# Attention scores copied, split and masked in two-bank steps instead of one-bank steps

## The chip, the cores and the metric

The kernel runs on one core of a Trainium2 chip. The metric is the device time of one execution in microseconds. A core has TensorE (PE; its weight loads, which overlap the matmuls, are listed as PEld), VectorE (DVE), ScalarE (ACT), GpSimd (POOL) and SyncE (SP, here the issuer of most DMAs). The engines run side by side, each in its own order, and are tied together by semaphores alone. TensorE writes to PSUM, in banks of 512 f32 columns per partition.

## What is computed

A block of a transformer on x of 8 batches x 1024 tokens x 512 features: `x = x + attention(layernorm(x))`, then `x = x + ffn(layernorm(x))`. The attention is linear and causal, with 16 heads of 32 features, relu features plus 1e-06, and a running sum of keys times values:

```python
qkv = (x @ qkv_w.T + qkv_b).reshape(b, l, 3, NUM_HEADS, HEAD_DIM)
q = jax.nn.relu(q) + FEATURE_EPS;  k = jax.nn.relu(k) + FEATURE_EPS
kv = jnp.cumsum(jnp.einsum('bhld,bhle->bhlde', k, v), axis=2)
num = jnp.einsum('bhld,bhlde->bhle', q, kv)
den = jnp.maximum(jnp.einsum('bhld,bhld->bhl', q, jnp.cumsum(k, axis=2))[..., None], DEN_EPS)
out = num / den        # then @ out_w.T + out_b
```

The ffn is one int8 matmul: the normalised x is divided by its largest absolute value over 127, rounded, multiplied with int8 weights and scaled back.

## The kernel before

The work has two stages. Attention takes the span up to about 1175 us, the ffn the rest. The change touches the attention alone.

The unit of the attention is a chunk of 128 tokens: 8 chunks to a batch, 64 in all. Two chunks are a pair (`GROUP`), and the projections of the next pair are made while a pair is worked on. An even chunk opens a pair, an odd one closes it. The loop over batches is written out for the first and the last batch and is a hardware loop for the six between. Within a chunk every engine has its order written out by hand (the `body` functions), and f32 accuracy is kept by splitting operands into a high and a low part and multiplying three times.

A causal chunk has two contributions. What earlier chunks bring comes from a state of keys times values (L509). What the chunk itself brings comes from scores, 128 keys x 128 queries for each of 16 heads, of which the half above the diagonal is set to zero. The scores go this way, in four groups r = 0 to 3 of four heads, each one PSUM bank of 512 columns; there are two banks, `sc[:, r % 2]`:

- TensorE `scores` (L448): 4 matmuls fill bank r % 2. Before group r it waits until the low part of group r - 2, the last reader of this bank, is done (semaphore `sc_low`).
- ScalarE `copy_scores` (L654) copies the bank into `am_hi`, rounded to f16.
- VectorE `split_scores` (L822) writes the rest, score minus `am_hi`, into `am_lo`, and increments `sc_low`.
- GpSimd (L374 to L382) zeroes the half above the diagonal in place, one `affine_select` of 512 columns for `am_hi` and one for `am_lo`.
- TensorE `outputs` (L493) waits for all four groups of masks (semaphore `masked`) and multiplies them with the values.

TensorE's order in a chunk: transposes of a later x, scores 0 and 1, transposes of the last chunk's attention, one or two projections, scores 2 and 3, the output projection of the last chunk (`project_out`, L476) with projections of the next pair around it, key transposes (L484, which wait for the residual, since both use the bank `misc`), the outputs in two halves, and key-value products for the state in two halves (`keys_values`, L522; the second half waits until VectorE has added the first to the state, L887).

VectorE's order: low part of the transposed x (L800), low parts of scores 0 and 1, of the attention (L830), two `qk_lo` subtractions (L816 or L819, both operands in SBUF), in odd chunks the values of the next pair (L806), low parts of scores 2 and 3, in odd chunks the moments of a layer norm (L765 to L771) and more values, then the residual (L837, after `project_out`), in even chunks two more `qk_lo`, in odd ones the rest of the layer norm (L778 to L793; L780 and L782 are products of two columns), then the moments of the finished x in even chunks, the normalisation of the outputs (L858 to L870), and the state (L887).

GpSimd's order: the masks, a bias addition (L344), and then in even chunks four additions of a small constant to q (L357), in odd ones the low parts of two blocks of values (L364). ScalarE has the copies between its other splits and features. The stacked score operands are moved by SyncE's DMAs.

Of the kernel before, what the change touches and what calls it, by code (L numbers as in the profile page):

```python
# [7 lines left out]
ALU = mybir.AluOpType  # L8
# [9 lines left out]
P = 128  # L18
# [11 lines left out]
def build(nc, x, qkv_wt, qkv_b, qk_b, out_wt, out_b, ffn_wt, ffn_scale, ffn_bias, out):  # L30
# [45 lines left out]
    with ExitStack() as top:  # L76
# [95 lines left out]
        with ExitStack() as one:  # L172
# [20 lines left out]
            v1 = buf(one, "v1", [P, 2, GROUP, HEADS, VW])  # L193
            v_hi = buf(one, "v_hi", [P, 2, GROUP, HEADS, VW], F16)
            v_lo = buf(one, "v_lo", [P, 2, GROUP, HEADS, VW], F16)
            am_hi = buf(one, "am_hi", [P, 4, HG, CHUNK], F16)
            am_lo = buf(one, "am_lo", [P, 4, HG, CHUNK], F16)
            qk_hi = buf(one, "qk_hi", [P, QK, GT], F16)
            qk_lo = buf(one, "qk_lo", [P, QK, GT], F16)

# [130 lines left out]
            @block.gpsimd  # L331
            def _(pool):
                pool.memset(ident[:, :], 0.0).then_inc(pool_consts, 1)
                pool.memset(state[:, :, :, :], 0.0).then_inc(pool_consts, 1)
                pool.memset(v1[:, :, :, :, :], 1.0).then_inc(pool_consts, 1)
                pool.memset(ones_bf[:, :], 1.0).then_inc(pool_consts, 1)
                pool.wait_ge(pool_consts, 4)
                pool.affine_select(out=ident[:, :], in_=ident[:, :], compare_op=ALU.not_equal, fill=1.0,
                                   base=0, pattern=[[-1, P]], channel_multiplier=1).then_inc(pool_consts, 1)

                def add_bias(b, c):

                    pool.wait_ge(xn_ready, upto(b, c))
                    pool.tensor_tensor(xs[:, c % CB, :], xs[:, c % CB, :], o_bias[:, :], ALU.add).then_inc(xb_ready, 1)  # L344

                pool.wait_ge(consts_loaded[3], 16)
                pool.tensor_tensor(squares[0:1, 2, :], bias_row, bias_row, ALU.mult).then_inc(bias_squared, 1)
                pool.wait_ge(consts_loaded[2], 16)
                for c in range(GROUP):
                    add_bias(0, c)  # L350

                def add_eps(b, g):

                    for i in range(HG):
# [12 lines left out]
                for c in range(GROUP, AHEAD):  # L367
                    add_bias(0, c)
                for j in range(GROUP):
                    split_values(0, j)  # L370

                def body(b, first, last):
                    for c in range(CB):
                        for r in range(4):  # L374

                            pool.wait_ge(sc_low, upto(b, c, 4, r + 1))
                            pool.nop(nofuse=True)
                            for am in (am_hi, am_lo):
                                ins = pool.affine_select(out=am[:, r, :, :], in_=am[:, r, :, :], compare_op=ALU.is_ge,  # L379
                                                         fill=0.0, base=0, pattern=[[0, HG], [1, CHUNK]],  # L380
                                                         channel_multiplier=-1)
                            ins.then_inc(masked, 1)  # L382
                        if not (last and c >= CB - AHEAD):
                            add_bias(b, c + AHEAD)
                        g = c // GROUP + 1
                        if not (last and g >= CB // GROUP):
                            if c % GROUP == 0:
                                add_eps(b, g)
                            else:
                                for j in range(GROUP):  # L390
                                    split_values(b, GROUP * g + j)

                batches(pool, body)

            @block.tensor
            def _(pe):
# [51 lines left out]
                def scores(b, c, r, first):  # L448

                    par, at = place(c)  # L450
                    if r == 0:

                        n = b * (CB // GROUP) + c // GROUP + 1
                        pe.wait_ge(stacked[0], n * STACK_DMAS * 16)
                        pe.wait_ge(stacked[1], n * STACK_DMAS * 16)
                    if not (first and c == 0 and r < 2):

                        pe.wait_ge(sc_low, upto(b, c, 4, r - 1))
                    for g in range(HG):
# [33 lines left out]
                def outputs(b, c, half, first):  # L493

                    par, at = place(c)
                    if not (first and c == 0):

                        pe.wait_ge(attn_ready, upto(b, c - 1, 2, half + 1))
                    if half == 0:

                        pe.wait_ge(v_lo_done, upto(b, c))
                        pe.wait_ge(masked, upto(b, c, 4))
                    clear = True
                    if c > 0:

                        pe.wait_ge(s_updated, upto_inner(b, c - 1, 2, half + 1))
                        for i in range(2):
                            g = 2 * half + i
                            pe.matmul(o[:, half, i * 4 * VW:(i + 1) * 4 * VW], q_t[:, par, g, at],  # L509
                                      state[:, g, :, :].rearrange("p h w -> p (h w)"),  # L510
                                      start=clear, stop=False, skip_group_check=True)
                            clear = False
                    for n in range(HB):
                        h = half * HB + n
                        for am, vp in ((am_hi, v_hi), (am_hi, v_lo), (am_lo, v_hi)):
                            mm = pe.matmul(o[:, half, n * VW:(n + 1) * VW], am[:, h % 4, h // 4, :],
                                           vp[:, par, c % GROUP, h, :], start=clear,
                                           stop=(n == HB - 1 and am is am_lo), skip_group_check=True)
                            clear = False
                    mm.then_inc(o_ready, 1)  # L520

# [86 lines left out]
            def _(act):  # L608
# [42 lines left out]
                    act.activation(v_hi[:, (c // GROUP) % 2, c % GROUP, :, :], v1[:, (c // GROUP) % 2, c % GROUP, :, :],  # L651
                                   ACT.Copy).then_inc(v_hi_done, 1)

                def copy_scores(b, c, r, first):  # L654

                    if r == 0 and not (first and c == 0):

                        act.wait_ge(o_ready, upto(b, c - 1, 2))
                    act.wait_ge(sc_ready, upto(b, c, 4, r + 1))
                    act.activation(am_hi[:, r, :, :], sc[:, r % 2, :, :], ACT.Copy, scale=SCORE_FACTOR).then_inc(sc_copied, 1)  # L660

                def split_attn(b, c):
                    act.wait_ge(at_ready, upto(b, c))
# [44 lines left out]
                def body(b, first, last):  # L708
                    for c in range(CB):
# [8 lines left out]
                            del todo[:n]  # L718

                        copy_scores(b, c, 0, first)  # L720
                        copy_scores(b, c, 1, first)
                        if not (first and c == 0):
                            split_attn(b, c - 1)
                        if more:
                            split_qk(b, c // GROUP + 1, (6, 7) if c % GROUP == 1 else (0, 1))
                        if c % GROUP == 0:
                            next_features(2)
                        copy_scores(b, c, 2, first)
                        copy_scores(b, c, 3, first)
                        if more and c % GROUP == 0:  # L730
                            split_qk(b, c // GROUP + 1, (2, 3))
                        if c % GROUP == 0:
# [25 lines left out]
            def _(dve):  # L758
# [60 lines left out]
                            dve.tensor_tensor(qk_lo[:, i, :], q_t[:, g % 2, i - HG, :], qk_hi[:, i, :], ALU.subtract  # L819
                                              ).then_inc(qk_lo_done, 1)  # L820

                def split_scores(b, c, r):  # L822

                    dve.wait_ge(sc_copied, upto(b, c, 4, r + 1))
                    dve.scalar_tensor_tensor(out=am_lo[:, r, :, :], in0=sc[:, r % 2, :, :], scalar=SCORE_FACTOR,  # L825
                                             in1=am_hi[:, r, :, :], op0=ALU.mult, op1=ALU.subtract).then_inc(sc_low, 1)

                def split_attn(b, c):
                    dve.wait_ge(at_hi_done, upto(b, c))
# [120 lines left out]
                def body(b, first, last):  # L950
                    for c in range(CB):
# [4 lines left out]
                        if not (last and c >= CB - AHEAD):  # L956
                            split_x(b, c + AHEAD)
                        split_scores(b, c, 0)
                        split_scores(b, c, 1)
# [6 lines left out]
                        split_scores(b, c, 2)  # L966
                        split_scores(b, c, 3)
# [372 lines left out]
```

## Time and profile before

| | |
|---|---|
| time | 1348.63 us, median of 3 runs (1346.75 to 1353.9) |
| profiled execution | span 1352.3 us from the first to the last instruction; the page gives no other time of it |
| TensorE busy | 1200.3 us (89%) |
| VectorE busy | 1144.7 us (85%) |
| GpSimd busy | 728.8 us (54%) |
| ScalarE busy | 604.8 us (45%) |
| masks, 512 of 512 columns | 174.1 us on `am_hi`, 173.8 us on `am_lo` |
| low parts of scores, 256 | 163.6 us, 679 ns each |
| copies of scores, 256 | 138.6 us, 596 ns each |

The page gives each engine's busy time and, for each group of instructions, the idle time ahead of it with the engine that ended it. Busy shares are means over stages. A timeline row is one instruction, or several alike (x2, x4) from the start of the first to the end of the last; an instruction's duration holds what it stands still for after it was issued. In brackets stands the time that its engine was idle before it, and who ended that.

### The profile page before, as it was taken

The page shows a single profiled execution, that of the slowest core. Times are in us where ns is not written, and L with a number is a line of the kernel's source. Part 1 is how long each engine was busy: PE and PEld are TensorE (multiplying, and loading weights), DVE is VectorE, ACT ScalarE, POOL GpSimd, SP SyncE. Part 2 cuts the span into 40 slices and gives each one's busy share as a digit, 9 for nine tenths or more (in the row PEclk, how much of TensorE's full clock was granted, in tenths as well). Part 3 has the DMA queues.
Part 4 walks back from the last instruction along what each step waited for, and adds up shares of the span by engine and source line. Part 5 has one row for each costly group of instructions (what it writes and reads, how often), then busy time and mean ns, then how long its engine had stood idle before and what let it go on. Part 6 is the DMA issues. An engine that isn't in the chain of part 4 may idle for free. (4 is left out here: it accounts for less than half of the span.)

```text
span 1352.3 us, 31955 instructions
## 1 busy us (share of the span) xinstructions
PE 1200.3 (89%) x10863; PEld 1039.8 (77%) x10863; DVE 1144.7 (85%) x2471; ACT 604.8 (45%) x1194; POOL 728.8 (54%) x851
## 2 busy tenths in 40 slices
PE   5789999999999999999999999999999998656665
PEld 3688898888888888888888888888888897522222
DVE  6578889888888878888988898988888977679998
ACT  4444444444444444443444444444444444245564
POOL 2355555555555545555555555555555554257775
PEclk9799999999999989999999999999999999867887
DMA  5122222222222222222222222222222213147633
GB/s 202 48 63 76 74 79 79 80 79 80 80 78 67 78 69 74 79 72 71 79 74 76 75 77 74 79 81 79 75 76 79 72 48 113 67 145 219 213 132 117
DMA packets 73950, 120.92 MB, mean 89 GB/s; under 512 B 16449, under 2 KB 16961, under 8 KB 73794
## 3 DMA queue, kind: packets, MB, share of 16 engines
q1 hardware_dynamic: 63328, 100.72, 26.7%
q10 hardware_dynamic: 10466, 18.10, 3.6%
q8 instruction: 99, 1.62, 0.5%
q14 instruction: 57, 0.47, 0.1%
HBM read 36.97 MB, written 31.46 MB: 51 GB/s over the span
## 5 line engine op out<-in xcount | busy, mean ns | idle before, releaser
L379 POOL TENSOR_SCALAR_AFFINE_SELECT am_hi<-am_hi 128x512 f16<-128x512 f16 x256 | 174.1, 680 | 386.1 <-DVE am_lo L825 386.1
L429 PE MATMUL unit<-xt_hi,w_hi 128*128 128x256 f32 x1024 | 305.8, 299 | 8.9 <-DVE xt_lo L800 8.0
L429 PE MATMUL unit<-xt_hi,w_lo 128*128 128x256 f32 x1024 | 291.4, 285 | 4.8 <-issue 4.8
L429 PE MATMUL unit<-xt_lo,w_hi 128*128 128x256 f32 x1024 | 291.6, 285 | 0.0
L429 PEld LDWEIGHTS unit<-xt_hi,w_hi 128*128 128x128 f32 x1024 | 196.9, 192 | 23.0 <-DVE xt_lo L800 12.9
L357 POOL TENSOR_SCALAR q_t<-q_t,eps_scaled 128x256 f32<-128x256 f32 x128 | 123.3, 963 | 147.4 <-ACT q_t L632 147.4
L429 PEld LDWEIGHTS unit<-xt_lo,w_hi 128*128 128x128 f32 x1024 | 196.9, 192 | 2.6
L429 PEld LDWEIGHTS unit<-xt_hi,w_lo 128*128 128x128 f32 x1024 | 196.5, 192 | 0.0
L632 ACT ACTIVATE q_t<-unit,qk_bias_scaled,qk_scale 128x256 f32<-128x256 f32 x128 | 72.3, 565 | 232.0 <-PE unit L429 232.0
L379 POOL TENSOR_SCALAR_AFFINE_SELECT am_lo<-am_lo 128x512 f16<-128x512 f16 x256 | 173.8, 679 | 0.0
L825 DVE SCALAR_TENSOR_TENSOR am_lo<-sc,am_hi 128x512 f16<-128x512 f32 x256 | 163.6, 679 | 9.8 <-ACT am_hi L660 9.7
L660 ACT ACTIVATE am_hi<-sc 128x512 f16<-128x512 f32 x256 | 138.6, 596 | 45.6 <-PE sc L461 45.5
L632 ACT ACTIVATE k_t<-unit,qk_bias_scaled,qk_scale 128x256 f32<-128x256 f32 x128 | 72.6, 567 | 143.0 <-PE unit L429 141.4
L887 DVE TENSOR_TENSOR state<-st,state 32x66 f32<-32x66 f32 x384 | 85.1, 222 | 50.0 <-PE st L533 45.3
L437 PE MATMUL unit<-w_hi,xt_hi 128*128 128x512 f32 x256 | 107.7, 421 | 3.6 <-DVE xt_lo L800 3.6
L816 DVE SCALAR_TENSOR_TENSOR qk_lo<-k_t,eps_scaled,qk_hi 128x256 f16<-128x256 f32 x128 | 105.7, 863 | 2.2 <-ACT qk_hi L641 2.2
L481 PE MATMUL misc<-wo_hi,at_hi 128*128 128x512 f32 x256 | 105.5, 412 | 1.9 <-DVE at_lo L830 1.8
L481 PE MATMUL misc<-wo_lo,at_hi 128*128 128x512 f32 x256 | 102.2, 399 | 0.0
L481 PE MATMUL misc<-wo_hi,at_lo 128*128 128x512 f32 x256 | 102.1, 399 | 0.0
L437 PE MATMUL unit<-w_lo,xt_hi 128*128 128x512 f32 x256 | 102.0, 398 | 0.0
L437 PE MATMUL unit<-w_hi,xt_lo 128*128 128x512 f32 x256 | 101.7, 397 | 0.0
L1145 PEld LDWEIGHTS tp<-ident_bf,xq 128*128 128x128 bf16 x256 | 19.1, 112 | 101.6 <-DVE xq L1282 85.7
(132 smaller groups left out, 3087.6 us busy)
## 6 DMA issues: line engine op xcount, KB each, us to landing
stack<-qk_hi SPq DMA_DIRECT2D x512, 64.0 KB, 2.0
xs<-x SPq DMA_DIRECT2D x64, 256.0 KB, 2.7
stack<-qk_lo SPq DMA_DIRECT2D x256, 64.0 KB, 2.0
out<-res ACTq DMA_DIRECT2D x64, 256.0 KB, 2.1
x_spill<-xs SPq DMA_DIRECT2D x56, 256.0 KB, 2.1
w_lo<-x_spill SPq DMA_DIRECT2D x44, 256.0 KB, 3.5
w_hi<-x_spill SPq DMA_DIRECT2D x12, 256.0 KB, 3.6
stack<-qkv_wt SPq DMA_DIRECT2D x2, 768.0 KB, 8.0
```

The lines of the kernel that those rows point to most:

```text
L357: pool.tensor_scalar(q_t[:, g % 2, i, :], q_t[:, g % 2, i, :], eps_scaled[:, 0:1], None, ALU.add).then_inc(q_eps_done, 1)
L379: ins = pool.affine_select(out=am[:, r, :, :], in_=am[:, r, :, :], compare_op=ALU.is_ge, fill=0.0, base=0, pattern=[[0, HG], [1, CHUNK]], ...
L429: mm = pe.matmul(dst[:, 0:GT], wp[:, k, f:f + P], xp[:, g % 2, k, :], start=(n == 0), stop=(n == len(terms) - 1))
L437: mm = pe.matmul(dst, xp[:, g % 2, k, j * P:(j + 1) * P], wp[:, k, 2 * E:3 * E], start=(n == 0), stop=(n == len(terms) - 1))
L481: mm = pe.matmul(misc[:, :], xp[:, k, :], wp[:, k, :], start=(n == 0), stop=(n == len(terms) - 1))
L632: act.activation((k_t if i < HG else q_t)[:, g % 2, i % HG, :], unit[:, unit_bank[("qk", i)], 0:GT], ACT.Relu, bias=qk_bias_scaled[:, f:f ...
L660: act.activation(am_hi[:, r, :, :], sc[:, r % 2, :, :], ACT.Copy, scale=SCORE_FACTOR).then_inc(sc_copied, 1)
L816: dve.scalar_tensor_tensor(out=qk_lo[:, i, :], in0=k_t[:, g % 2, i, :], scalar=eps_scaled[:, 1:2], in1=qk_hi[:, i, :], op0=ALU.add, op1=AL ...
L825: dve.scalar_tensor_tensor(out=am_lo[:, r, :, :], in0=sc[:, r % 2, :, :], scalar=SCORE_FACTOR, in1=am_hi[:, r, :, :], op0=ALU.mult, op1=AL ...
L887: ins = dve.tensor_tensor(own, new, own, ALU.add)
L1145: mm = pe.transpose(tp[t % 2][:, k, :], xq[:, t % 4, k * P:(k + 1) * P], ident_bf[:, :])
```

## The change

`am_hi` and `am_lo` become one buffer `am`, in the order half, part (high or low), bank, head, query, so that the high and the low scores of two groups lie side by side. A half h is groups 2h and 2h + 1, both banks. ScalarE copies both banks with one instruction of 1024 columns, after TensorE has filled both; VectorE subtracts both with one; GpSimd masks high and low of both, 2048 columns, with one. TensorE waits before groups 0 and 2 alone, for the last half's low part. ScalarE's and VectorE's `body` call the two functions once where they called them twice. The counts of the semaphores follow. The columns worked on are the same.

```diff
-            am_hi = buf(one, "am_hi", [P, 4, HG, CHUNK], F16)
-            am_lo = buf(one, "am_lo", [P, 4, HG, CHUNK], F16)
+            am = buf(one, "am", [P, 2, 2, 2, HG, CHUNK], F16)
...
-                        for r in range(4):
+                        for h in range(2):
-                            pool.wait_ge(sc_low, upto(b, c, 4, r + 1))
+                            pool.wait_ge(sc_low, upto(b, c, 2, h + 1))
                             pool.nop(nofuse=True)
-                            for am in (am_hi, am_lo):
-                                ins = pool.affine_select(out=am[:, r, :, :], in_=am[:, r, :, :], compare_op=ALU.is_ge,
-                                                         fill=0.0, base=0, pattern=[[0, HG], [1, CHUNK]],
-                                                         channel_multiplier=-1)
-                            ins.then_inc(masked, 1)
+                            own = am[:, h, :, :, :, :].rearrange("p a r g t -> p (a r g) t")
+                            pool.affine_select(out=own, in_=own, compare_op=ALU.is_ge, fill=0.0, base=0,
+                                               pattern=[[0, 4 * HG], [1, CHUNK]], channel_multiplier=-1).then_inc(masked, 1)
...
-                    if not (first and c == 0 and r < 2):
-                        pe.wait_ge(sc_low, upto(b, c, 4, r - 1))
+                    if r % 2 == 0 and not (first and c == 0 and r == 0):
+                        pe.wait_ge(sc_low, upto(b, c, 2, r // 2))
...
-                    act.wait_ge(sc_ready, upto(b, c, 4, r + 1))
-                    act.activation(am_hi[:, r, :, :], sc[:, r % 2, :, :], ACT.Copy, scale=SCORE_FACTOR).then_inc(sc_copied, 1)
+                    act.wait_ge(sc_ready, upto(b, c, 4, 2 * h + 2))
+                    act.activation(am[:, h, 0, :, :, :], sc[:, :, :, :], ACT.Copy, scale=SCORE_FACTOR).then_inc(sc_copied, 1)
...
-                    dve.wait_ge(sc_copied, upto(b, c, 4, r + 1))
-                    dve.scalar_tensor_tensor(out=am_lo[:, r, :, :], in0=sc[:, r % 2, :, :], scalar=SCORE_FACTOR,
-                                             in1=am_hi[:, r, :, :], op0=ALU.mult, op1=ALU.subtract).then_inc(sc_low, 1)
+                    dve.wait_ge(sc_copied, upto(b, c, 2, h + 1))
+                    dve.scalar_tensor_tensor(out=am[:, h, 1, :, :, :], in0=sc[:, :, :, :], scalar=SCORE_FACTOR,
+                                             in1=am[:, h, 0, :, :, :], op0=ALU.mult, op1=ALU.subtract).then_inc(sc_low, 1)
```

## Rows read from the trace of the kernel before

**Rows 1.** The page's first part: busy time, share of the span and instructions of each engine

```profile
PE 1200.3 (89%) x10863; PEld 1039.8 (77%) x10863; DVE 1144.7 (85%) x2471; ACT 604.8 (45%) x1194; POOL 728.8 (54%) x851
```

**Rows 2.** Waits, 80 to 1150 us: engine, line, awaited: us in total, times, longest

```profile
...
DVE xs L837 <- PE misc L481: 40.4, 61, 2.0
...
PE st L533 <- DVE state L887: 19.1, 23, 1.4
...
PE unit L429 <- DVE xt_lo L800: 8.0, 24, 0.5
DVE am_lo L825 <- ACT am_hi L660: 6.6, 5, 3.2
```

**Rows 3.** Timeline, TensorE, odd and even chunk: start us, us, what, [idle before <-releaser]

```profile
540.47 0.62 PE L461 MATMUL sc<-stack 96*128 96x128 f16 x8
...
547.99 0.60 PE L490 MATMUL misc<-ident,k_t 128*128 128x128 f32 x4
...
553.55 0.72 PE L533 MATMUL st<-v,kn 128*128 128x132 f32 x4 [0.80 <-DVE state L887]
...
564.06 0.62 PE L509 MATMUL o<-state,q_t 128*128 128x132 f32 x4
```

**Rows 4.** Timeline, VectorE, odd chunk

```profile
...
537.50 0.76 DVE L819 TENSOR_TENSOR qk_lo<-q_t,qk_hi 128x256 f16<-128x256 f32 x2
...
538.90 1.28 DVE L825 SCALAR_TENSOR_TENSOR am_lo<-sc,am_hi 128x512 f16<-128x512 f32 x2
...
540.70 1.29 DVE L819 TENSOR_TENSOR qk_lo<-q_t,qk_hi 128x256 f16<-128x256 f32 x2
...
542.57 1.27 DVE L825 SCALAR_TENSOR_TENSOR am_lo<-sc,am_hi 128x512 f16<-128x512 f32 x2
...
545.36 0.44 DVE L771 TENSOR_SCALAR ve<-mv 128x2 f32<-128x2 f32 x1
...
546.77 0.69 DVE L837 TENSOR_TENSOR xs<-misc,xs 128x512 f32<-128x512 f32 x1 [0.33 <-PE misc L481]
...
548.25 1.11 DVE L782 TENSOR_TENSOR t<-t,ve 128x2 f32<-128x2 f32 x1
```

**Rows 5.** Timeline, GpSimd, the same chunk

```profile
...
539.72 0.64 POOL L379 TENSOR_SCALAR_AFFINE_SELECT am_hi<-am_hi 128x512 f16<-128x512 f16 x1 [1.98 <-DVE am_lo L825]
...
540.89 0.82 POOL L379 TENSOR_SCALAR_AFFINE_SELECT am_hi<-am_hi 128x512 f16<-128x512 f16 x1
...
544.55 0.64 POOL L379 TENSOR_SCALAR_AFFINE_SELECT am_hi<-am_hi 128x512 f16<-128x512 f16 x1
545.13 0.64 POOL L379 TENSOR_SCALAR_AFFINE_SELECT am_lo<-am_lo 128x512 f16<-128x512 f16 x1
...
546.99 2.36 POOL L364 TENSOR_TENSOR v_lo<-v,v_hi 128x528 f16<-128x528 f32 x2
```

**Rows 6.** Timeline, VectorE, ramp-up, GpSimd idle

```profile
...
57.93 0.16 DVE L782 TENSOR_TENSOR t<-t,ve 128x2 f32<-128x2 f32 x1
```

**Rows 7.** Groups by line: out<-in, shapes, xcount | busy us, mean ns | idle before, releaser

```profile
...
L825 DVE SCALAR_TENSOR_TENSOR am_lo<-sc,am_hi 128x512 f16<-128x512 f32 x256 | 163.6, 679 | 9.8 <-ACT am_hi L660 9.7
L660 ACT ACTIVATE am_hi<-sc 128x512 f16<-128x512 f32 x256 | 138.6, 596 | 45.6 <-PE sc L461 45.5
```

**Rows 8.** The same view: a 256-column read of PSUM, a 128-column select

```profile
...
L870 DVE TENSOR_TENSOR attn<-o,rden 128x256 f32<-128x256 f32 x128 | 54.4, 425 | 8.8
...
L338 POOL TENSOR_SCALAR_AFFINE_SELECT ident<-ident 128x128 f32<-128x128 f32 x1 | 0.3, 292 | 0.5 <-POOL ones_bf L336 0.5
```

**Rows 9.** Timeline, VectorE, even chunk

```profile
...
562.39 0.69 DVE L837 TENSOR_TENSOR xs<-misc,xs 128x512 f32<-128x512 f32 x1 [0.91 <-PE misc L481]
563.00 2.10 DVE L816 SCALAR_TENSOR_TENSOR qk_lo<-k_t,eps_scaled,qk_hi 128x256 f16<-128x256 f32 x2
...
571.71 0.93 DVE L887 TENSOR_TENSOR state<-st,state 32x66 f32<-32x66 f32 x4 [1.94 <-PE st L533]
```

**Rows 10.** Timeline, GpSimd, even chunk: its last mask

```profile
...
562.77 0.64 POOL L379 TENSOR_SCALAR_AFFINE_SELECT am_lo<-am_lo 128x512 f16<-128x512 f16 x1
```

More of the change, by code:

```diff
@@ L501, in outputs @@
                         pe.wait_ge(v_lo_done, upto(b, c))
-                        pe.wait_ge(masked, upto(b, c, 4))
+                        pe.wait_ge(masked, upto(b, c, 2))
                     clear = True
@@ L514, in outputs @@
                         h = half * HB + n
-                        for am, vp in ((am_hi, v_hi), (am_hi, v_lo), (am_lo, v_hi)):
-                            mm = pe.matmul(o[:, half, n * VW:(n + 1) * VW], am[:, h % 4, h // 4, :],
+                        for lo, vp in ((0, v_hi), (0, v_lo), (1, v_hi)):
+                            mm = pe.matmul(o[:, half, n * VW:(n + 1) * VW], am[:, h % 4 // 2, lo, h % 2, h // 4, :],
                                            vp[:, par, c % GROUP, h, :], start=clear,
-                                           stop=(n == HB - 1 and am is am_lo), skip_group_check=True)
+                                           stop=(n == HB - 1 and lo == 1), skip_group_check=True)
                             clear = False
@@ L652, in split_values, with copy_scores @@
                                    ACT.Copy).then_inc(v_hi_done, 1)
-                def copy_scores(b, c, r, first):
-                    if r == 0 and not (first and c == 0):
+                def copy_scores(b, c, h, first):
+                    if h == 0 and not (first and c == 0):
                         act.wait_ge(o_ready, upto(b, c - 1, 2))
-                    act.wait_ge(sc_ready, upto(b, c, 4, r + 1))
-                    act.activation(am_hi[:, r, :, :], sc[:, r % 2, :, :], ACT.Copy, scale=SCORE_FACTOR).then_inc(sc_copied, 1)
+                    act.wait_ge(sc_ready, upto(b, c, 4, 2 * h + 2))
+                    act.activation(am[:, h, 0, :, :, :], sc[:, :, :, :], ACT.Copy, scale=SCORE_FACTOR).then_inc(sc_copied, 1)
                 def split_attn(b, c):
@@ L720, in body @@
                         copy_scores(b, c, 0, first)
-                        copy_scores(b, c, 1, first)
                         if not (first and c == 0):
@@ L727, in body @@
                             next_features(2)
-                        copy_scores(b, c, 2, first)
-                        copy_scores(b, c, 3, first)
+                        copy_scores(b, c, 1, first)
                         if more and c % GROUP == 0:
@@ L820, in split_qk, with split_scores @@
                                               ).then_inc(qk_lo_done, 1)
-                def split_scores(b, c, r):
-                    dve.wait_ge(sc_copied, upto(b, c, 4, r + 1))
-                    dve.scalar_tensor_tensor(out=am_lo[:, r, :, :], in0=sc[:, r % 2, :, :], scalar=SCORE_FACTOR,
-                                             in1=am_hi[:, r, :, :], op0=ALU.mult, op1=ALU.subtract).then_inc(sc_low, 1)
+                def split_scores(b, c, h):
+                    dve.wait_ge(sc_copied, upto(b, c, 2, h + 1))
+                    dve.scalar_tensor_tensor(out=am[:, h, 1, :, :, :], in0=sc[:, :, :, :], scalar=SCORE_FACTOR,
+                                             in1=am[:, h, 0, :, :, :], op0=ALU.mult, op1=ALU.subtract).then_inc(sc_low, 1)
                 def split_attn(b, c):
@@ L958, in body @@
                         split_scores(b, c, 0)
-                        split_scores(b, c, 1)
                         if not (first and c == 0):
@@ L965, in body @@
                             finish_values(b, g, 0)
-                        split_scores(b, c, 2)
-                        split_scores(b, c, 3)
+                        split_scores(b, c, 1)
                         if next_ln:
```

## The prediction, made before the changed kernel was timed

> **What bounds the kernel now.** I read the page's busy shares first: TensorE is busy 89% of the span and VectorE 85%, ScalarE 45%, GpSimd 54% [rows 1]. That names two candidates, so next came the waits in the long attention stage (80 to 1150 us) [rows 2]. Before the residual addition VectorE waits for TensorE's output projection 61 times, once in nearly every chunk, 40.4 us in all. TensorE waits for VectorE far less: 19.1 us for the state update and 8.0 us for the low part of the transposed x. So the stage runs at TensorE's pace, and once in a pair of chunks VectorE is a little late: in the pair looked at, TensorE sits idle 0.80 us before its key-value product at 553.55 [rows 3]. What VectorE saves ahead of the residual falls into a wait that is there already; what it loses behind it, or loses beyond that wait, TensorE pays.
>
> Then the timelines, to see what shares a resource with the masks. In the odd chunk two qk_lo subtractions take 1.29 us while GpSimd masks run, and 0.76 us at 537.50, where no mask runs [rows 4]; a mask beside them takes 0.82 us against 0.64 for the others [rows 5]. A VectorE operation of two columns (L782) takes 1.11 us at 548.25 and ends as GpSimd's second value split does (546.99 + 2.36 = 549.35) [rows 4, 5]; in the ramp-up, without GpSimd, it takes 0.16 us [rows 6]. Another of two columns, L771, takes 0.44 us and ends as the last mask does (545.36 + 0.44 = 545.80; 545.13 + 0.64 = 545.77). So a VectorE operation on SBUF of this kind stands still until the GpSimd instruction in progress is over, and then GpSimd's next one waits for it: they take turns, one instruction each.
>
> **Part by part.** *Copy and split.* 256 copies become 128, 256 low parts become 128 [rows 7]. VectorE: 679 ns for 512 columns and 425 ns for 256 from PSUM [rows 7, 8], so 0.99 ns a column; 1024 columns are 1.19 us. Two of 512 end 1.28 us after the first starts [rows 4], so 0.09 us goes per pair, 128 x 0.09 = 11 us over the kernel. Bounds: 0.68 us (no cost per column) to 1.36 us. The copy is at most 2 x 0.596 us; ScalarE is 45% busy and has the slack. All of the saving lies ahead of the residual wait: worth nothing by itself. The price is latency: TensorE's third group now needs both low parts of the first half. In the odd chunk these end at 538.90 + 1.19 = 540.09 [rows 4], and TensorE comes to that group at 540.47 [rows 3]: covered by 0.4 us. In the even chunk it is much the same. Semaphore waits on TensorE fall from four to two; I price that at nothing.
>
> *The mask.* Four of 512 columns become one of 2048. The 128-column select takes 292 ns and the 512-column one, undisturbed, 0.64 us [rows 5, 8]: (640 - 292) / 384 = 0.91 ns a column, so 2048 columns are 0.64 + 1536 x 0.91 ns = 2.0 us. Bounds: 0.64 us if further columns cost nothing, which the 128-column row speaks against, and four at the spacing of 0.58 to 0.59 from 544.55 to 545.13 [rows 5], 2.36 us. I take 2.0, of which 1.96 until the next can start, since the slope is of the same operation. GpSimd saves 0.4 us per half, but the mask starts only when both groups are split, and for 1.96 us it is one instruction.
>
> *Odd chunk, step by step (old clock).* A mask starts 0.14 us after its low part (538.90 + 0.68 = 539.58, mask at 539.72) [rows 4, 5], so the first runs from 540.23 to 542.19. The qk_lo pair, due at 540.6, meets a GpSimd that does not end after 0.6 us: it starts at 542.19 and, alone, takes about 0.73, to 542.9 instead of 541.99: 0.92 late. The second low part gains 0.08, so it ends at 544.68 instead of 543.84, and its mask runs from 544.82 to 546.78 instead of ending at 545.77. L771 stands still until then: 1.0 late. The residual started at 546.77 after a wait of 0.33, so VectorE had been free at 546.44; now it starts at 547.4 and ends at 548.1, and TensorE's key transposes, at 547.99 [rows 3], lose about 0.2. GpSimd's bias addition follows its mask (545.77 to 546.99 now, 1.2 us, so to 548.0) and the two value splits take 2.36 more, to 550.35 instead of 549.35. L782 waits for the second again: **1.0 us late**, and nothing from there to the state update has slack, so TensorE's stall of 0.80 becomes 1.8.
>
> *Even chunk.* The order of the first half is the same, and so is its delay; the residual there has 0.91 us of wait in front of it [rows 9], which takes that up. The second mask ends 1.0 late as in the odd chunk, at 564.41 instead of 563.41 [rows 10]. TensorE's outputs, at 564.06 [rows 3], need it, and 0.14 more for the semaphore: 564.55, **0.5 us late**. The two qk_lo after the residual (2.10 us already [rows 9], waiting for a mask and a bias addition) lose another 1.1, inside the 1.94 us that VectorE waits for the second key-value product.
>
> *Sum.* A batch has four odd and four even chunks. The first chunk has slack (VectorE waits there for the second half's copy, five times in all [rows 2]), and the last has no state update, so its delay shows as 0.1 us on the next batch's transposes. Per batch 3 x 1.0 + 3 x 0.5 + 0.1 = 4.6 us, in seven batches 32 us. The last batch has no layer norm from its second pair on, so only about 3 us; the ramp-up's mask wait and the last chunk, where masks are the path, 0.7. Together 36 us on a span of 1352.3, 1388 us, a factor 1.027. The page gives no time for what lies around the span, and the runs have a median of 1348.6: 1348.6 x 1.027 = **1385 us**. With masks of 2.36 us each mask adds 0.4: the odd chunk costs 1.8 and the even one 1.3, and the first and last chunk of a batch 0.3 and 0.9: 3 x 1.8 + 3 x 1.3 + 1.2 = 10.5 per batch, 7 x 10.5 + 9 = 83 us, a span of 1435, 1431 us beside the runs.
>
> The rows show stalls behind GpSimd instructions of 1.2 us at most; a longer one is not in the trace. The Trainium skill, SBUF — State Buffer, "Who interferes with whom", says that the pair of ports which VectorE and GpSimd share goes to whoever issues first for the whole instruction, and that the other is blocked, not slowed. It speaks against this change: by it the 2.0 us above are lost in one piece. By a sharing at the old granularity they would not be, and the sum would be near zero.
>
> **Rivals.** *The long mask does not block.* If GpSimd gave VectorE its turn inside the 2048 columns, as it does now at every 512, the qk_lo pair would keep its 1.29 us, the second low part would end within 0.1 of now, and the second mask in the even chunk near 563.9, just when it is wanted. What is left is 1 to 3 us: 1350 us. For it: I have no instruction this long. Against: L782 waits through a whole 1.2 us instruction [rows 4, 5]. This is the case on the other side of no change; it decides at the port.
>
> *Mask without a saving.* 2.36 us each, 1431 us, as above. For it: the slope comes from one f32 instruction. Against: the 128-column row is the same operation, and a fixed part must go with three instructions fewer.
>
> *Faster.* The path that makes TensorE wait goes through GpSimd's value splits. If the second mask ended earlier than 545.77 these would too, and up to the 19.1 + 8.0 us of TensorE's waits [rows 2] could go: 1348.6 - 27 = 1322 us at best, half of it 1335. It needs a 2048-column mask under 1 us, or VectorE's pairs reaching the port before the mask does, so that they take 0.76; the mask leads by 0.4 us in both chunks.
>
> **How the numbers follow.** Forecast 66% (its own range 1375 to 1410, from 0.1 us on each mask and the slack at the loop's ends), mask without a saving 15%, no blocking 13%, faster 6%. About 0.5% is what a measurement can tell from no change, so slower is 81%, same 13%, faster 6%. The range takes in the no-change case below and reaches to where the expensive masks begin to be left out: 1345 to 1430 us.
>
> **What would show it.** In the changed trace: one mask of 1.9 to 2.1 us; low parts of 1.19 and copies near 1.0 us; qk_lo of 1.5 us and more behind each first mask; L771 and L782 ending with a mask and a value split; TensorE's idle before the state-dependent product in odd chunks 1.6 to 2.0 us instead of 0.80; a new wait of TensorE's outputs for the mask in even chunks, about 0.5 us; the wait before the residual mostly gone. If qk_lo stays near 0.65 us beside a long mask, the blocking is wrong and with it the forecast. If VectorE's waits before the residual stay as they are, the delay never left its slack.

## The result and the profile after

The changed kernel takes 1396.85 us (median of 4 runs, 1396.65 to 1400.7) against 1350.49 us for the kernel before (median of 4 runs, 1346.75 to 1353.9: the three of the table ahead and one more): a ratio of 1.0345, 95% interval 1.0319 to 1.0371. It is 3.45% slower. The forecast was 1385 us, 2.7% slower, in a range of 1345 to 1430. The span of the profiled execution went from 1352.3 to 1394.8 us, 42.5 us more. One execution in the experiments below took 1693.96 us at a granted clock of 0.648, where the others had 0.95 to 0.97, and is left out of its kernel's time.

The page's line of busy time, to be read beside [rows 1]:

```profile
PE 1215.5 (87%) x10863; PEld 1041.8 (75%) x10863; DVE 1242.9 (89%) x2343; ACT 598.3 (43%) x1066; POOL 656.3 (47%) x467
```

VectorE has 128 instructions fewer and is busy 98 us longer; GpSimd has 384 fewer and is busy 73 us less. So VectorE, which has fewer instructions to run, needs more time for them. The groups by line and shape say where (busy us, mean ns of one, then idle time ahead of it):

```profile
L378 POOL TENSOR_SCALAR_AFFINE_SELECT am<-am 128x2048 f16<-128x2048 f16 x128 | 256.9, 2007 | 518.5 <-DVE am L820 518.5
...
L811 DVE SCALAR_TENSOR_TENSOR qk_lo<-k_t,eps_scaled,qk_hi 128x256 f16<-128x256 f32 x128 | 170.7, 1372 | 1.4 <-ACT qk_hi L638 1.4
...
L820 DVE SCALAR_TENSOR_TENSOR am<-sc,am 128x1024 f16<-128x1024 f32 x128 | 155.2, 1212 | 5.6 <-ACT am L657 5.5
...
L657 ACT ACTIVATE am<-sc 128x1024 f16<-128x1024 f32 x128 | 130.9, 1023 | 58.5 <-PE sc L458 58.5
...
L814 DVE TENSOR_TENSOR qk_lo<-q_t,qk_hi 128x256 f16<-128x256 f32 x128 | 96.7, 796 | 3.2 <-ACT qk_hi L643 2.3
```

The three changed operations cost what was worked out for them. Two groups that the diff does not touch are the ones that moved, `qk_lo` for k and for q. Before, they were:

```profile
L816 DVE SCALAR_TENSOR_TENSOR qk_lo<-k_t,eps_scaled,qk_hi 128x256 f16<-128x256 f32 x128 | 105.7, 863 | 2.2 <-ACT qk_hi L641 2.2
...
L819 DVE TENSOR_TENSOR qk_lo<-q_t,qk_hi 128x256 f16<-128x256 f32 x128 | 67.3, 566 | 3.2 <-ACT qk_hi L646 2.3
```

The mean went from 863 to 1372 ns for k and from 566 to 796 ns for q. Together these 256 instructions take 94 us more; VectorE as a whole takes 98 us more.

The waits in the attention stage (80 to 1190 us: total us, times, longest), beside [rows 2]:

```profile
PE st L530 <- DVE state L882: 37.1, 23, 1.6
...
PE o L506 <- POOL am L378: 8.9, 23, 0.8
...
PEld misc L487 <- DVE xs L832: 5.2, 23, 1.2
...
DVE xs L832 <- PE misc L478: 3.6, 4, 1.6
```

VectorE's wait before the residual, 40.4 us in 61 places, is gone but for 4 of them: the slack that VectorE had in front of TensorE is used up. TensorE's wait for the state went from 19.1 to 37.1 us in the same 23 places; its wait for the masks at the outputs (L506) is new. These two add 18.0 + 8.9 = 27 us of the 42.5. The wait of TensorE's weight load for the residual, ahead of the key transposes, went from 1.2 us in one place to 5.2 in 23; weight loads overlap the matmuls, so this time can't simply be added (in the odd chunk below, the key transposes start 0.13 us later).

VectorE's timeline in the odd chunk that begins at 552.82 and the even chunk that begins at 571.59 (start, us, engine, line), beside [rows 4] and [rows 9]:

```profile
555.38 1.21 DVE L820 SCALAR_TENSOR_TENSOR am<-sc,am 128x1024 f16<-128x1024 f32 x1
...
557.11 2.24 DVE L814 TENSOR_TENSOR qk_lo<-q_t,qk_hi 128x256 f16<-128x256 f32 x2
...
562.66 0.64 DVE L766 TENSOR_SCALAR ve<-mv 128x2 f32<-128x2 f32 x1
...
563.87 0.68 DVE L832 TENSOR_TENSOR xs<-misc,xs 128x512 f32<-128x512 f32 x1
...
565.74 1.11 DVE L777 TENSOR_TENSOR t<-t,ve 128x2 f32<-128x2 f32 x1
...
580.47 3.21 DVE L811 SCALAR_TENSOR_TENSOR qk_lo<-k_t,eps_scaled,qk_hi 128x256 f16<-128x256 f32 x2
```

And GpSimd's in the same chunks (in brackets its idle time ahead, and what ended it), beside [rows 5] and [rows 10]:

```profile
556.73 2.00 POOL L378 TENSOR_SCALAR_AFFINE_SELECT am<-am 128x2048 f16<-128x2048 f16 x1 [2.51 <-DVE am L820]
561.27 2.00 POOL L378 TENSOR_SCALAR_AFFINE_SELECT am<-am 128x2048 f16<-128x2048 f16 x1 [2.53 <-DVE am L820]
...
564.50 2.33 POOL L363 TENSOR_TENSOR v_lo<-v,v_hi 128x528 f16<-128x528 f32 x2
...
579.98 2.00 POOL L378 TENSOR_SCALAR_AFFINE_SELECT am<-am 128x2048 f16<-128x2048 f16 x1 [1.94 <-DVE am L820]
581.95 1.45 POOL L343 TENSOR_TENSOR xs<-xs,o_bias 128x512 f32<-128x512 f32 x1
```

Lay the two over each other. A "pair" here is two `qk_lo` operations in a row, one row of the timeline. The mask from 556.73 ends at 558.73; the `qk_lo` pair issued at 557.11 ends at 559.35, 0.62 later, so nearly all of the 0.76 us that a pair takes with no mask beside it [rows 4] came after the mask. L766, two columns, lasts 0.64 us and ends at 563.30, with the mask (563.27). L777, also two columns, ends at 566.85, with the second value split (566.83). In the even chunk a pair meets the second mask (to 581.98) and, in its second half, GpSimd's bias addition (to 583.40): 3.21 us, to 583.68.

TensorE in the same chunks, beside [rows 3]:

```profile
564.60 0.66 PE L487 MATMUL misc<-ident,k_t 128*128 128x128 f32 x4
...
571.03 0.72 PE L530 MATMUL st<-v,kn 128*128 128x132 f32 x4 [1.63 <-DVE state L882]
...
582.04 0.72 PE L506 MATMUL o<-state,q_t 128*128 128x132 f32 x4 [0.35 <-POOL am L378]
```

The stall of 0.80 us before the key-value product is 1.63, and the even chunk's outputs stand 0.35 us for the mask. The length of a chunk is read from TensorE's transposes of x, which open it, before and after:

```profile
536.34 0.60 PE L417 MATMUL unit<-ident,xn 128*128 128x128 f32 x4
...
554.10 0.60 PE L417 MATMUL unit<-ident,xn 128*128 128x128 f32 x4
...
571.51 0.60 PE L417 MATMUL unit<-ident,xn 128*128 128x128 f32 x4
```

```profile
552.82 0.60 PE L414 MATMUL unit<-ident,xn 128*128 128x128 f32 x4
...
571.59 0.60 PE L414 MATMUL unit<-ident,xn 128*128 128x128 f32 x4
...
589.59 0.60 PE L414 MATMUL unit<-ident,xn 128*128 128x128 f32 x4
```

The odd chunk went from 17.76 to 18.77 us, the even one from 17.41 to 18.00.

### The profile page after: what moved, and what is told of

Its sections match the earlier page's. It is cut to its first block and busy times, and to the rows that moved or that the text cites. A ratio compares the mean times of both kernels' runs of the same rounds, so it can differ in the third digit from the quotient of the medians.

```text
span 1394.8 us, 30833 instructions
## 1 busy us (share of the span) xinstructions
PE 1215.5 (87%) x10863; PEld 1041.8 (75%) x10863; DVE 1242.9 (89%) x2343; ACT 598.3 (43%) x1066; POOL 656.3 (47%) x467
## 5 line engine op out<-in xcount | busy, mean ns | idle before, releaser
L378 POOL TENSOR_SCALAR_AFFINE_SELECT am<-am 128x2048 f16<-128x2048 f16 x128 | 256.9, 2007 | 518.5 <-DVE am L820 518.5
L811 DVE SCALAR_TENSOR_TENSOR qk_lo<-k_t,eps_scaled,qk_hi 128x256 f16<-128x256 f32 x128 | 170.7, 1372 | 1.4 <-ACT qk_hi L638 1.4
L820 DVE SCALAR_TENSOR_TENSOR am<-sc,am 128x1024 f16<-128x1024 f32 x128 | 155.2, 1212 | 5.6 <-ACT am L657 5.5
L657 ACT ACTIVATE am<-sc 128x1024 f16<-128x1024 f32 x128 | 130.9, 1023 | 58.5 <-PE sc L458 58.5
L530 PE MATMUL st<-v,kn 128*128 128x132 f32 x448 | 77.0, 294 | 41.2 <-DVE state L882 38.5
L513 PE MATMUL o<-v_hi,am 128*128 128x33 f16 x2048 | 97.5, 178 | 4.6 <-POOL am L378 4.4
```

The source lines that it names most:

```text
L378: pool.affine_select(out=own, in_=own, compare_op=ALU.is_ge, fill=0.0, base=0, pattern=[[0, 4 * HG], [1, CHUNK]], channel_multiplier=-1).t ...
L513: mm = pe.matmul(o[:, half, n * VW:(n + 1) * VW], am[:, h % 4 // 2, lo, h % 2, h // 4, :], vp[:, par, c % GROUP, h, :], start=clear, stop= ...
L530: mm = pe.matmul(st[:, i * 4 * VW:(i + 1) * 4 * VW], kn[:, g, :], v1[:, par, c % GROUP, 4 * g:4 * g + 4, :].rearrange("p h w -> p (h w)"), ...
L657: act.activation(am[:, h, 0, :, :, :], sc[:, :, :, :], ACT.Copy, scale=SCORE_FACTOR).then_inc(sc_copied, 1)
L811: dve.scalar_tensor_tensor(out=qk_lo[:, i, :], in0=k_t[:, g % 2, i, :], scalar=eps_scaled[:, 1:2], in1=qk_hi[:, i, :], op0=ALU.add, op1=AL ...
L820: dve.scalar_tensor_tensor(out=am[:, h, 1, :, :, :], in0=sc[:, :, :, :], scalar=SCORE_FACTOR, in1=am[:, h, 0, :, :, :], op0=ALU.mult, op1= ...
```

## The experiments

Theory A, that of the prediction: a VectorE operation on two SBUF operands stands still until GpSimd's instruction in progress is over, so one mask of 2048 columns costs in one piece what four of 512 gave back in between. Theory B: the price is latency, in two parts. The mask of a half cannot begin until both its groups are split (the late start), and the joint copy and low part each wait for two banks where one was enough (the joint copies). In the expectations "port theory" is A, "latency theory" is the second part of B, and "old clock" means times on the timeline of the kernel before.

**The mask alone, and the mask cut up.** The first keeps copies and low parts bank by bank, as before, and only joins the masks:

```diff
-  for r in range(4): pool.wait_ge(sc_low, upto(b, c, 4, r + 1)); ...   # am_hi, then am_lo, 512 columns each
+  for h in range(2): pool.wait_ge(sc_low, upto(b, c, 4, 2 * h + 2))
+      pool.affine_select(out=own, in_=own, ..., pattern=[[0, 4 * HG], [1, CHUNK]], ...)
```

> Only the mask of 2048 columns: copies and low parts go one bank at a time as in the kernel before, one mask covers two groups. Port theory: low parts end 0.09 us later than with two banks, everything else as in the changed kernel: 1395 to 1403 us. Latency theory: TensorE's waits for the low parts are those of before, so the time is too, 1350 us.

Measured: 1404.55 us, ratio 1.0371 (1.0349 to 1.0394), just above the 1395 to 1403 of A and far from 1350. The joint mask alone brings the whole loss, and the joint copies and low parts take at most a little of it back (1.0345 with them; the intervals overlap).

```profile
560.91 2.24 DVE L817 TENSOR_TENSOR qk_lo<-q_t,qk_hi 128x256 f16<-128x256 f32 x2
```

The pair lasts as long as in the changed kernel. So the joint copies are not what makes the changed kernel slow. But the late start is part of this kernel too, so it does not yet part A from the first part of B. The other two keep all of the change and cut the mask into two of 1024 or four of 512 columns, after the same wait:

```diff
-  own = am[:, h, :, :, :, :]; pool.affine_select(own, ...)
+  for a in range(2): own = am[:, h, a, :, :, :]; pool.affine_select(own, ...)                           # 1024
+  for r in range(2): for a in range(2): own = am[:, h, a, r, :, :]; pool.affine_select(own, ...)        # 512
```

> The changed kernel with each mask cut into two of 1024 columns (high, low), 1.09 us each by the slope of 0.89 ns a column. Port theory: the two instructions of the qk_lo pair now wait once each, behind half a mask each: the first until 541.28, the second until 542.5, and the pair ends 0.9 us late as with one long mask. So nothing is won although no instruction is longer than 1.1 us: 1395 us, between 1388 and 1400. If the cost followed the longest stall alone it would lie half way, 1384 us. Latency theory: 1397 us.

> The changed kernel with each mask of 2048 columns cut into four of 512 again; copies and low parts still cover two banks. Port theory (VectorE stands still behind one long mask): the qk_lo pairs go back to 1.3 us, L766 to about 0.4 us. What stays is that the four masks of a half start only when both groups are split, about 0.5 us later than in the kernel before, and end so much later: 0.5 us on TensorE's stall in odd chunks, 0.4 at its outputs in even ones, 0.3 in a batch's first: 7.3 batches x (3 x 0.5 + 3 x 0.4 + 0.3) = 22 us, 1372 us. Latency theory (the joint copies and low parts cost the time): as slow as the changed kernel, 1397 us or more, since GpSimd takes longer again.

Measured: with 1024 columns 1406.41 us, ratio 1.0394 (1.0351 to 1.0437); with 512 columns 1389.11 us, 1.0254 (1.0231 to 1.0276). The first is above the 1388 to 1400 that A asked for, and no faster than the changed kernel (the intervals overlap). The second fits neither theory: A, with 22 us for the late start, asked for 1372, and latency for 1397 or more. `qk_lo` pairs of the two kernels, 1024 and then 512 columns, and the masks beside the first:

```profile
562.65 2.22 DVE L816 TENSOR_TENSOR qk_lo<-q_t,qk_hi 128x256 f16<-128x256 f32 x2
```

```profile
562.27 2.32 POOL L379 TENSOR_SCALAR_AFFINE_SELECT am<-am 128x1024 f16<-128x1024 f16 x2 [2.51 <-DVE am L822]
```

```profile
553.17 1.30 DVE L817 TENSOR_TENSOR qk_lo<-q_t,qk_hi 128x256 f16<-128x256 f32 x2
```

With 1024 columns a mask lasts 1.16 us, and the pair takes 2.22 all the same: each of its two operations waits for one GpSimd instruction, and two waits of half the length are one of the whole. At 512 columns the pair is back at 1.30, the price of before, and still 2.5% are lost. So the collision is real, and 17 us beyond A's 1372 are left for something that I had put at nothing.

**The late start alone.** Copies and low parts bank by bank, four masks of 512 columns, but none before both groups of the half are split:

```diff
-  for r in range(4): pool.wait_ge(sc_low, upto(b, c, 4, r + 1))
+  for h in range(2): pool.wait_ge(sc_low, upto(b, c, 4, 2 * h + 2))
       ...                                         # four masks of 512 columns
```

> The kernel before, one bank at a time, with four masks of 512 per half, but GpSimd starts the four only when both groups of the half are split. It separates the late start from the joint copies in the run with four masks per half (1389 us). If the late start is what cost there: 1385 to 1392 us. If the joint copies and low parts did it: 1354 us.

Measured: 1372.61 us, ratio 1.0143 (1.0106 to 1.0179), between the two. The waits of TensorE (80 to 1190 us), of this kernel and then of the one with joint copies and masks of 512 columns:

```profile
PE st L533 <- DVE state L888: 31.6, 24, 1.5
...
PE o L509 <- POOL am L380: 2.8, 6, 1.4
```

```profile
PE o L509 <- POOL am L380: 13.7, 23, 0.8
...
PE o L516 <- POOL am L380: 4.1, 7, 0.7
```

Starting the masks late costs 18 us (22 were expected for it), and the wait for the state is 12.5 us longer than the 19.1 of before. This delay, too, reaches TensorE through a stall of VectorE: later masks mean later value splits, and the two-column product of the odd chunk, 0.64 us before (547.57, L780), stands behind one for 1.25:

```profile
555.57 1.25 DVE L781 TENSOR_TENSOR t<-r 128x2 f32<-128x2 f32 x1
```

Joining the copies costs 16 us more once the masks are 512 wide, and TensorE's outputs wait for masks 13.7 + 4.1 - 2.8 = 15 us longer. VectorE's low part in the second half of an even chunk shows where they lose it, single ones first, then the joint one:

```profile
568.84 1.28 DVE L826 SCALAR_TENSOR_TENSOR am<-sc,am 128x512 f16<-128x512 f32 x2
```

```profile
573.62 1.22 DVE L823 SCALAR_TENSOR_TENSOR am<-sc,am 128x1024 f16<-128x1024 f32 x1 [0.35 <-ACT am L660]
```

The half's first copy starts at 568.15 in the one and at 572.57 in the other, so the low part begins 0.69 us behind it where the first bank's copy is enough and 1.05 where both must be copied. In a kernel with the masks four in a row, 2.4 to 2.8 us, the outputs then wait. In the changed kernel the same copy and low part lie like this:

```profile
577.01 1.02 ACT L657 ACTIVATE am<-sc 128x1024 f16<-128x1024 f32 x1
```

```profile
578.63 1.21 DVE L820 SCALAR_TENSOR_TENSOR am<-sc,am 128x1024 f16<-128x1024 f32 x1
```

The copy is done at 578.03, 0.6 us before VectorE comes to the low part, because the `qk_lo` pair ahead of it stood behind a long mask (to 578.04). Where VectorE is late anyway, the latency of a joint copy does not show, and joining cost nothing in the changed kernel.

**The change without the collision.** There are two ways to take the collision away and leave the late start and the joint copies. First GpSimd writes the same columns at nearly the same length without reading: a memset in place of the select, so that the masks are left out:

```diff
-  pool.affine_select(out=own, in_=own, ...)
+  pool.memset(own, 0.0)
```

> The masks are left out: in their place GpSimd writes zeros over the same 2048 columns, so the scores don't count in this output. About as long as a mask by the memset rows of the ramp-up (0.83 ns a column: 1.8 us), at the same place, with the same semaphores, but it reads nothing. Port theory, if it is GpSimd's reads that VectorE's second operand collides with: the qk_lo pairs run unhindered in about 0.8 us, the halves follow earlier, GpSimd's value splits end up to 0.5 us earlier than before: 1338 to 1350 us. If it is the length of the GpSimd instruction that holds the outputs and the value splits up, or the joint copies: 1388 us or more.

Measured: 1345.25 us, ratio 0.9922 (0.9897 to 0.9947), as A expected. VectorE, then GpSimd:

```profile
551.25 0.87 DVE L810 SCALAR_TENSOR_TENSOR qk_lo<-k_t,eps_scaled,qk_hi 128x256 f16<-128x256 f32 x2
...
568.13 0.75 DVE L813 TENSOR_TENSOR qk_lo<-q_t,qk_hi 128x256 f16<-128x256 f32 x2
...
572.39 0.43 DVE L765 TENSOR_SCALAR ve<-mv 128x2 f32<-128x2 f32 x1
```

```profile
550.85 1.80 POOL L378 MEMSET am<- 128x2048 f16 x1 [9.20 <-DVE am L819]
...
567.74 1.80 POOL L378 MEMSET am<- 128x2048 f16 x1 [2.51 <-DVE am L819]
...
571.00 1.80 POOL L378 MEMSET am<- 128x2048 f16 x1 [1.45 <-DVE am L819]
```

Both pairs run inside a GpSimd instruction of 1.80 us (550.85 to 552.65, 567.74 to 569.54) and take 0.87 and 0.75 us. L765, a tensor_scalar of two columns, still ends with the memset (572.82, 572.80). So for the `qk_lo` operations it is not enough that GpSimd is busy; what the memset leaves out is the mask's reading. The Trainium skill, SBUF — State Buffer, "Who interferes with whom", says that a VectorE instruction with two SBUF inputs contends with a GpSimd instruction that reads SBUF, not with one that only writes, and that tensor_scalar can run in a two-port mode, in which it contends with GpSimd. The pairs (0.87 and 0.75 us) agree with the first; on the second, L765 does stand still behind a memset, but no row shows in which mode it ran. The memset is 0.2 us shorter than the mask, which muddies the time, so the other side was taken away as well: GpSimd keeps its masks, and the `qk_lo` operations read one operand. The first attempt reads k or q alone, with pointer scalars (one value per partition, read from SBUF); the subtraction of the high part is left out:

```diff
-  dve.scalar_tensor_tensor(qk_lo[:, i, :], k_t[...], eps_scaled[:, 1:2], qk_hi[:, i, :], ADD, SUBTRACT)   # q: tensor_tensor
+  dve.tensor_scalar(qk_lo[:, i, :], src, eps_scaled[:, 1:2], eps_scaled[:, 1:2], SUBTRACT, MULT)
```

> The changed kernel with its real masks of 2048 columns, but the qk_lo operations read one tensor from SBUF instead of two (the subtraction of qk_hi is left out, so the low parts are not those of the reference). Port theory, from VectorE's side: they no longer stand still behind the masks; second low parts follow 0.9 us earlier, second masks end at 545.9 and 563.9 on the old clock (against 545.77 and 563.41): 1350 to 1362 us. If the mask's length or its late start is the cost by itself: 1385 us or more.

Measured: 1384.46 us, ratio 1.0242 (1.0199 to 1.0285), far from 1350 to 1362 and close to the 1385 of the rival. A pair beside a mask that runs from 551.55 to 553.56:

```profile
551.93 2.10 DVE L811 TENSOR_SCALAR qk_lo<-q_t,eps_scaled 128x256 f16<-128x256 f32 x2
```

This form collides too, so the run does not tell what the change costs without a collision. The second attempt replaces each by a maximum over the same 256 columns, with the low parts of k and q left at zero, in the changed kernel and in the one before:

```diff
+  dve.tensor_reduce(qk_probe[:, i:i + 1], src, AX.X, ALU.max)
```

> The run with one-tensor qk_lo operations did not take the collision away (2.10 us for a pair beside a long mask), so it couldn't decide. Here each qk_lo operation of the changed kernel is a maximum over the same 256 columns instead, a kind of operation whose time does not move beside GpSimd in the traces (0.69 us for 512 columns before and after); the low parts of q and k stay zero, which leaves that subtraction out. Masks of 2048 columns and joint copies stay. Port theory: pair 0.8 us, second masks end at about 545.5 and 564 on the old clock, so 1342 to 1356 us, and within 0.7% of the same edit on the kernel before. If long or late masks cost by themselves: 1380 us or more.

> The same maximum in place of qk_lo in the kernel before (low parts zero, the subtraction left out). Its pairs had cost 1.29 us beside short masks: 0.5 us less each, absorbed in part by the wait before the residual; GpSimd's second masks start and end about 0.4 us earlier in odd chunks, so TensorE's 0.80 falls to 0.4: 1340 to 1350 us. It is the base for the run above.

Measured: the change so altered 1344.58 us (ratio 0.9933, 0.9911 to 0.9956), the kernel before so altered 1336.94 (0.9881, 0.985 to 0.9912), which is under the 1340 to 1350 expected. The two are 0.6% apart, as A asked. The pair and the mask beside it, changed kernel:

```profile
565.14 0.74 DVE L812 TENSOR_REDUCE qk_probe<-q_t 128x1 f32<-128x256 f32 x2
```

```profile
564.76 2.01 POOL L379 TENSOR_SCALAR_AFFINE_SELECT am<-am 128x2048 f16<-128x2048 f16 x1 [2.49 <-DVE am L817]
```

```profile
PE st L531 <- DVE state L879: 15.4, 24, 1.4
```

0.74 us inside a mask of 2.01; TensorE waits for the state 15.4 us instead of 37.1. This settles the cause, and the size roughly: with the collision of `qk_lo` the change costs 1396.85 - 1350.49 = 46 us, without it 1344.58 - 1336.94 = 8 us (by the intervals of the ratios, 8 give or take 5). So about 38 of the 46 us come from `qk_lo` operations standing still. The late start's 18 us, measured with masks of 512 columns and with the `qk_lo` stalls in place, are not to be added; what the late start and the joint copies cost without these stalls is within the 8.

**The other stall of this kind.** The layer norm's small products of two columns (L775, L777) stand still behind GpSimd too. Written column by column, with a pointer scalar in place of the second operand, in the changed kernel and in the one before:

```diff
-  dve.tensor_tensor(t0[:, :], r0[:, :], r0[:, :], ALU.mult)                           # and three more like it
+  for j in range(2): dve.tensor_scalar(t0[:, j:j+1], r0[:, j:j+1], r0[:, j:j+1], None, ALU.mult)
```

> The changed kernel with the small layer-norm products of VectorE (squares of r0, their product with ve, the last product) written column by column with the second factor as a per-partition scalar, so that each reads one tensor operand: six operations of one column for four of two. If such an operation doesn't collide with GpSimd's value splits, the 1.0 us stalls before and after L775 go and TensorE's 1.63 us in odd chunks falls to 0.2 or nothing: 8 x 3 x 1.4 = 34 us, and up to 8 x 3 x 0.3 of the xt_lo wait: 1357 to 1363 us. What the masks do to the outputs of even chunks (0.6 us) stays. If it collides all the same: 1397 us.

> The kernel before with the same rewriting of the small layer-norm products. If VectorE's stall behind the value splits is what makes TensorE wait 0.8 us before the key-value product in odd chunks, that wait goes: 8 x 3 x 0.8 = 19 us, up to 27 with the 0.3 us of xt_lo: 1327 to 1335 us beside a before of 1354. If that wait has another cause, or the new form collides as well: 1354 us.

Measured: in the changed kernel 1384.77 us (median of four; ratio 1.0206, 1.0173 to 1.0238). That is a gain of 12 us by the times and 19 by the ratios to the kernel before run with each, where 34 to 40 were expected. In the kernel before 1341.29 (0.9903, 0.9878 to 0.9928), a gain of 13 us where 19 to 27 were expected. VectorE in the first, and then the second's VectorE, the GpSimd work beside it, and TensorE's wait for the state:

```profile
561.12 0.33 DVE L780 TENSOR_SCALAR t<-r 128x1 f32<-128x1 f32 x2
...
562.23 1.81 DVE L796 TENSOR_SCALAR xn<-xs,mv,rstd 128x512 f32<-128x512 f32 x2
```

```profile
539.36 1.40 DVE L801 TENSOR_SCALAR xn<-xs,mv,rstd 128x512 f32<-128x512 f32 x2
```

```profile
537.67 2.35 POOL L364 TENSOR_TENSOR v_lo<-v,v_hi 128x528 f16<-128x528 f32 x2
```

```profile
PE st L533 <- DVE state L895: 2.8, 2, 1.4
```

One-column operations do not stand still (0.33 us for two, in the middle of a value split), but then `xn`, the normalised x, comes earlier and meets the split in their place. In the kernel before, the split is nearly over by then (540.02): `xn` takes 1.40 us, the wait for the state falls from 19.1 to 2.8 us and the span of the profiled execution by 16. In the changed kernel the split lies 1.0 us later and `xn` takes 1.81, where it takes 1.00 with no split beside it. I had not counted `xn` as an operation that collides. The kernel before with this edit is the fastest here that computes everything, 1% under the kernel before and under the changed kernel by more.

## Why the prediction was right, and where it was short

- *Costs of the operations.* Mask 2.0 us forecast, 2.007 measured; low part 1.19 and 1.212; copy about 1.0 and 1.023. The rivals "mask without a saving" (2.36 us) and "faster" (under 1 us) fall with the first.
- *Blocking in one piece.* The pair behind the first mask was to last 1.5 us and more; 2.24. The rival "the long mask does not block" falls here, and the memset and the maximum show that the block is what costs: about 38 of 46 us.
- *Odd chunk, +1.0 us.* 1.01 measured. Step by step, from the start of the chunk: the two columns of `ve` end at 10.48 instead of 9.46, the key transposes start at 11.78 instead of 11.65 (0.13; forecast 0.2), the two-column product ends at 14.03 instead of 13.02, the key-value product starts at 18.21 instead of 17.21. TensorE's stall in front of it is 1.63, not 1.8, since TensorE has lost part of the delay at the key transposes already.
- *Even chunk, +0.5 us.* The outputs start 10.45 us into the chunk instead of 9.96, 0.49 late; the chunk is 0.59 longer. The `qk_lo` after the residual grew from 2.10 to 3.21, as forecast, and was hidden in VectorE's wait.
- *Wait before the residual "mostly gone".* 61 places to 4.
- *The sum was 6.5 us short:* 36 us forecast on the span, 42.5 measured. The term that was mis-sized is the passage from one batch to the next, its last and its first chunk, priced at 0.1 us because VectorE waits in a first chunk. By TensorE's transposes of the attention (L472 before, L469 after) these two chunks together take about 0.8 us more, from 1.6 less to 2.1 more over the seven passages, so the figure is rough. New waits lie in them: outputs for the mask (L513, 1.7 us in all) and the first state product for VectorE (L880, 2.7 us in seven batches). With 3 x 1.01 + 3 x 0.59 + 0.8 a batch loses 5.6 us instead of 4.6; seven batches lost 40 us instead of 32. The forecast of 1385 is 12 us low in all: besides the sum, the medians of the runs lie 46.4 us apart where the two profiled executions lie 42.5, and the base was 1348.6 instead of 1350.49.
- *Latency "covered by 0.4 us".* This was said of TensorE's third group, and it held: the low part ends at 556.59 and TensorE comes to the group at 556.95. The wait of the low part for a copy of two banks has no term in the sum. It did no harm, by luck, since the stall on `qk_lo` hid it; with masks of 512 columns it costs 16 us.

What stays open: why `xn`, and the tensor_scalar on one SBUF operand with pointer scalars, collide while the one-column ones do not. The rows show it, and no run took the form apart. Which wait makes up the 8 us that are left without the collision was not followed up. A version of the change that computes everything and keeps `qk_lo` off the masks was not tried.

## What to carry to other kernels

Merging instructions on an off-path engine can lengthen the path engine: before joining GpSimd instructions, list the VectorE operations that run beside them and read in the trace whether these end with GpSimd's instruction ends. If they do, the length of one GpSimd instruction is what each of them can lose, and the time saved on the engine joined (here 73 us of GpSimd's) is no gain at all where that engine has slack. And when a probe is meant to take a collision away, read the duration of the probed instruction first: one of the two probes on `qk_lo` here still collided, and its time alone would have argued against the right cause.

## What the runs showed of the hardware

- Cutting one GpSimd instruction of 2.0 us into two of 1.16 does not help two VectorE operations in a row: the engines take turns, one instruction each, and the pair takes 2.22 us against 2.24. Masks of 512 columns (0.64 us, 0.82 beside a pair) give 1.30.
- A VectorE operation with two SBUF operands runs at its own pace beside a GpSimd memset (0.75 us for two inside 1.80), and a maximum over one operand does so beside a mask (0.74 inside 2.01); a tensor_scalar on one SBUF operand stands still with 2 columns (0.64 us, to the end of a mask), with 256 (2.10 for two beside a mask) and with 512 (1.81 for two behind a value split, 1.00 without), one of a single column does not (0.33 for two).
